# A selective scan whose dx is formed one stage earlier and whose skip term is added by TensorE

**Profiler page.** How to read it: one execution, slowest core, us unless ns; L and a number is a source line. 1 busy time by engine, 2 the same in 40 slices (tenths; PEclk the granted TensorE clock), 3 DMA queues, 4 the chain that set the end, 5 groups by cost and what they waited for, 6 DMA issues and landing times. The chain is left out here.

```text
span 1639.4 us, 26176 instructions
## 1 busy us (share of the span) xinstructions
PE 1213.3 (74%) x7283; PEld 834.3 (51%) x7284; DVE 1081.1 (66%) x2624; ACT 775.1 (47%) x2016; POOL 813.4 (50%) x746
## 2 busy tenths in 40 slices
PE   3568899988998758886579927999998438622763
PEld 1125555555554525665546616887877125611542
DVE  5759999898997636664633375566665877667223
ACT  5567777767775236663123324555664125200321
POOL 3009998998997136663167622333332640101774
PEclk9789999999999859997579967899996659655896
DMA  4023333333231300000521210000000020300115
GB/s 139 8 86 116 123 122 119 132 122 127 117 125 55 98 26 2 0 0 18 201 38 50 43 55 1 1 0 0 0 1 1 1 52 0 104 0 2 52 51 132
DMA packets 47059, 95.06 MB, mean 58 GB/s; under 512 B 5154, under 2 KB 34338, under 8 KB 41858
## 3 DMA queue, kind: packets, MB, share of 16 engines
q1 hardware_dynamic: 33218, 79.05, 13.7%
q0 software_dynamic: 5312, 10.89, 2.8%
q10 hardware_dynamic: 8448, 4.20, 0.8%
HBM read 79.77 MB, written 14.35 MB: 57 GB/s over the span
## 5 line engine op out<-in xcount | busy, mean ns | idle before, releaser
L718 POOL TENSOR_TENSOR rec_hc<-rec_hst,scan_cb 128x1024 f32<-128x1024 f32 x128 | 301.9, 2358 | 37.0 <-DVE rec_hst L666 31.6
L573 PE MATMUL ps<-rec_hc,wts 128*128 128x512 f32 x512 | 253.7, 619 | 29.2 <-POOL rec_hc L718 17.6
L664 DVE TENSOR_TENSOR_SCAN rec_hst<-ps,rec_uL 128x512 f32<-128x512 f32 x128 | 155.4, 1214 | 30.9 <-ACT rec_decR L629 17.0
L563 PEld LDWEIGHTS ps<-rec_diag,rec_dxT 128*128 128x128 f32 x1024 | 135.4, 195 | 76.6 <-issue 66.1
L1285 PE MATMUL ps<-lstm_h,wts 128*128 (+1 forms) x1024 | 148.5, 294 | 11.1 <-DVE lstm_h L1473 10.5
L1285 PEld LDWEIGHTS ps<-lstm_h,wts 128*128 128x128 f32 x1024 | 139.6, 209 | 26.2 <-issue 14.1
L666 DVE TENSOR_TENSOR_SCAN rec_hst<-rec_decR,ps 128x512 f32<-128x512 f32 x128 | 152.9, 1194 | 0.0
L563 PE MATMUL ps<-rec_diag,rec_dxT 128*128 128x128 f32 x1024 | 139.0, 279 | 13.1 <-ACT rec_diag L622 11.0
L573 PEld LDWEIGHTS ps<-rec_hc,wts 128*128 128x128 f32 x512 | 88.0, 192 | 104.7 <-issue 63.8
L629 ACT ACTIVATE ps<-scan_delta,scan_negA 128x252 f32 (+1 forms) x256 | 110.3, 462 | 65.1 <-DVE rec_hst L666 65.1
L207 POOL TENSOR_TENSOR n_rstd<-n_a,neghalf 128x8 f32<-128x8 f32 x24 | 40.6, 1693 | 190.5 <-DVE n_a L165 190.5
(11 more groups left out here) (382 smaller groups left out, 2815.8 us busy)
## 6 DMA issues: line engine op xcount, KB each, us to landing
scan_cb<-bc_rows SPq DMA_DIRECT2D x32, 1024.0 KB, 4.6
scan_bb<-b_left SPq DMA_DIRECT2D x32, 512.0 KB, 3.6
sw_w<-in_w SPq DMA_DIRECT2D x2, 2048.0 KB
wts<-in_packed SPq DMA_DIRECT2D x1, 2548.0 KB, 11.6
X<-in_x SPq DMA_DIRECT2D x4, 512.0 KB, 5.6
ctxT<-in_ctxT SPq DMA_DIRECT2D x1, 2048.0 KB, 8.5
results<-zero SPq DMA_DIRECT2D x8, 256.0 KB, 7.7
sw_b<-in_b SPq DMA_DIRECT2D x1, 2048.0 KB
```

The costliest lines, as they stand in the source:

```text
L563: ins = pe.matmul(bank_u[n % SR][:, at:at + P], dxT[:, r, j, h * P:(h + 1) * P], diag[:, n % SR, j, :], start=True, stop=True, skip_group_ ...
L573: ins = pe.matmul(bank_y[h], g.ident, hc[:, n % LR, h, :], start=(n == 0), stop=(n == NS - 1))
L664: ve.tensor_tensor_scan(hst[:, n % LR, 0, :], decL[n % SR], uL[:, n % SR].rearrange("p h t -> p (h t)"), 0.0, ALU.mult, ALU.add)
L718: pool.tensor_tensor(sides(hc[:, n % LR]), hst[:, n % LR].rearrange("p a (h t) -> p a h t", h=H), row, ALU.mult).then_inc(hcready, 1)
```

**Starting point.**

| | before |
|---|---|
| median of 3 runs, us | 1641.79 (1641.45 to 1642.94) |
| the profiled execution, us | 1640.64 |
| its span, us | 1639.4 |
| mean granted clock of TensorE | 0.854 |
| busy PE / DVE / ACT / POOL, us | 1213.3 / 1081.1 / 775.1 / 813.4 |
| DMA queue 1, share of 16 engines | 13.7% |

**Reference program.**

```python
xs = jax.nn.silu(xc.transpose(0, 2, 1))
delta = jax.nn.softplus(xs @ wd1.T @ wd2.T + wd2_b)
A = -jnp.exp(A_log)
Bm = xs @ wb.T
Cm = xs @ wc.T
def step(h, inp):
    d_l, b_l, c_l, x_l = inp
    h = jnp.exp(d_l[:, :, None] * A) * h + (d_l * x_l)[:, :, None] * b_l[:, None, :]
    y_l = jnp.einsum('ben,bn->be', h, c_l)
    return (h, y_l)
...
y = ys.transpose(1, 0, 2)
y = y + xs * W_D
```

**Modification.** dx is no longer a tile of its own. Each finished chunk of xs is written to DRAM during the projection; in the delta stage GpSimd multiplies delta into xs in place for chunks 0 to 6, and for chunk 7 at the start of the recurrence. The right half of a chunk's dx is copied to a small tile dxR by a DMA ahead of the transposes. xs of each chunk is read back from DRAM into xr, and TensorE adds W_D xs to the sum through a diagonal after the last state. ScalarE copies y from PSUM to xs behind its work for state 3 of the next chunk. ScalarE's copy of the turned half moves from state 9 to state 11.

```diff
--- before.py
+++ after.py
@@ -273,11 +273,14 @@
         GS = 4
         LEFT = CH // 2
         RIGHT = (CH - LEFT) // P
-        dx = sb("dx", [P, 2, H, CH])
+        dx = xs
+        dxR = sb("dxR", [P, H, CH - LEFT])
         cb = sb("cb", [P, 2, GS, CH])
         bb = sb("bb", [P, 2, GS, LEFT])
         bT = sb("bT", [P, NC * RIGHT * NS])
         c_in, b_in = [sem(f"c_in{k}") for k in range(2)], [sem(f"b_in{k}") for k in range(2)]
+
+        spilled = sem("spilled")
 
         def load_b(sp, k):
 
@@ -304,6 +307,12 @@
             chain = sem2("chain")
             by_batch = lambda t: t.rearrange("p (b s) -> p b s", s=S)
             with nc.Block() as block:
+
+                @block.sync
+                def _(sp):
+                    for c in range(NC):
+                        sp.wait_ge(silu, c + 3)
+                        sp.dma_start(g.xs_dram[c], xs[:, :, c * CH:(c + 1) * CH]).then_inc(spilled, 16)
 
                 @block.tensor
                 def _(pe):
@@ -505,8 +514,21 @@
                 @block.gpsimd
                 def _(pool):
 
+                    pool.wait_ge(spilled, 16 * NC)
+                    pool.wait_ge(bc, 2)
                     pool.wait_ge(dl, 3)
-                    pool.tensor_tensor(dx[:, 0], delta[:, :, 0:CH], xs[:, :, 0:CH], ALU.mult)
+                    pool.tensor_tensor(dxR[:], delta[:, :, LEFT:CH], xs[:, :, LEFT:CH], ALU.mult).then_inc(dx0, 1)
+                    pool.wait_ge(dx0, 1)
+
+                    def step(c, r, last):
+                        if last:
+                            return
+                        cs = bass.ts(c, CH)
+                        pool.wait_ge(dl, c + 3)
+                        alone(pool)
+                        pool.tensor_tensor(dx[:, :, cs], delta[:, :, cs], xs[:, :, cs], ALU.mult)
+
+                    paired(pool, step)
 
 
         with ExitStack() as c2:
@@ -520,10 +542,14 @@
             decR = sb2("decR", [P, SR, H * LEFT])
             diag = sb2("diag", [P, SR, RIGHT, P])
             dxT = sb2("dxT", [P, 2, RIGHT, H * P])
+            xr = sb2("xr", [P, 2, H, CH])
+            x_in = [sem2(f"x_in{k}") for k in range(2)]
+            skip = sb2("skip", [P, H, P])
+            skipped = sem2("skipped")
             dxL = g.bank[0][:, 0:H * MINE].rearrange("p (h t) -> p h t", h=H)
             bank_t, bank_u, decL, bank_y = g.bank[1], g.bank[2:4], g.bank[4:6], g.bank[6:8]
-            decay, spread, uright, uready, upool, hready, hcready, summed, dxr, dxl, turned, tcopied, zeroed, yout = (
-                sem2(n) for n in ("decay", "spread", "uright", "uready", "upool", "hready", "hcready", "summed", "dxr", "dxl", "turned", "tcopied", "zeroed", "yout"))
+            decay, spread, uright, uready, upool, hready, hcready, summed, dx_last, staged, dxl, turned, tcopied, zeroed, yout = (
+                sem2(n) for n in ("decay", "spread", "uright", "uready", "upool", "hready", "hcready", "summed", "dx_last", "staged", "dxl", "turned", "tcopied", "zeroed", "yout"))
             later = lambda t: t.rearrange("p (b s) -> p b s", s=S)[:, :, 1:S]
             of_half = lambda t, h: later(t[:, h * LEFT:(h + 1) * LEFT])
             sides = lambda t: t.rearrange("p h (a t) -> p a h t", a=2)
@@ -534,13 +560,28 @@
                 if n % GS == 0:
                     eng.wait_ge(arrived[n // GS % 2], c * 32 + (n // (2 * GS) * 16 + 16))
 
-            AHEAD, TURN_AT = 2, 9
+            AHEAD, TURN_AT, OUT_AT = 2, 9, 3
             with nc.Block() as block:
 
                 @block.sync
                 def _(sp):
+                    def load_x(c):
+
+                        sp.dma_start(xr[:, c % 2], g.xs_dram[c]).then_inc(x_in[c % 2], 16)
+
+                    for c in range(2):
+                        load_x(c)
                     for k in range(2, NC * GS):
                         done = GS * (k - 1)
+                        if k % GS == 2 and k // GS < NC - 1:
+                            if k // GS == NC - 2:
+                                sp.wait_ge(dx_last, 1)
+                            sp.wait_ge(turned, k // GS + 1)
+                            at = (k // GS + 1) * CH + LEFT
+                            sp.dma_start(dxR[:], dx[:, :, at:at + CH - LEFT]).then_inc(staged, 16)
+                        if k % GS == 2 and GS < k < GS * (NC - 1):
+                            sp.wait_ge(yout, k // GS + 1)
+                            load_x(k // GS + 1)
                         sp.wait_ge(uready, done)
                         sp.wait_ge(upool, done)
                         load_b(sp, k)
@@ -564,49 +605,59 @@
                                                 start=True, stop=True, skip_group_check=True)
                         ins.then_inc(uright, 1)
 
-                    def sum_up(c, n):
+                    def sum_up(c, r, n):
 
                         if n == 0:
                             pe.wait_ge(yout, c + 1)
                         pe.wait_ge(hcready, c * NS + (n + 1 + LR))
                         for h in range(H):
-                            ins = pe.matmul(bank_y[h], g.ident, hc[:, n % LR, h, :], start=(n == 0), stop=(n == NS - 1))
+                            ins = pe.matmul(bank_y[h], g.ident, hc[:, n % LR, h, :], start=(n == 0), stop=False)
+                        if n == NS - 1:
+                            pe.wait_ge(x_in[r], c // 2 * 16 + 16 if type(c) is int else (c - r) * 8 + 16)
+                            for h in range(H):
+                                ins = pe.matmul(bank_y[h], skip[:, h, :], xr[:, r, h, :], start=False, stop=True)
                         ins.then_inc(summed, 1)
 
                     def turn(c, r):
 
-                        pe.wait_ge(dxr, c + 1)
                         for j in range(RIGHT):
                             for h in range(H):
                                 at = (j * H + h) * P
-                                ins = pe.transpose(bank_t[:, at:at + P], dx[:, r, h, LEFT + j * P:LEFT + (j + 1) * P], g.ident)
+                                ins = pe.transpose(bank_t[:, at:at + P], dxR[:, h, j * P:(j + 1) * P], g.ident)
                         ins.then_inc(turned, 1)
 
                     def step(c, r, last):
                         for n in range(AHEAD, NS):
                             right(c, r, n)
-                            sum_up(c, n - AHEAD)
+                            sum_up(c, r, n - AHEAD)
                             if not last and n == TURN_AT:
+                                pe.wait_ge(staged, c * 16 + 16)
                                 turn(c + 1, 1 - r)
                         for n in range(AHEAD):
                             if not last:
                                 right(c + 1, 1 - r, n)
-                            sum_up(c, NS - AHEAD + n)
+                            sum_up(c, r, NS - AHEAD + n)
 
                     turn(0, 0)
                     for n in range(AHEAD):
                         right(0, 0, n)
+                    pe.wait_ge(skipped, 1)
                     paired(pe, step)
 
                 @block.scalar
                 def _(act):
                     act.sem_inc(uright, SR)
+                    act.sem_inc(yout, 1)
                     act.preload_act_table(ACT.Exp)
 
                     def take_left(c, r):
 
-                        act.wait_ge(dxr, c + 1)
-                        act.activation(dxL, dx[:, r, :, 0:MINE], ACT.Copy).then_inc(dxl, 1)
+                        act.activation(dxL, dx[:, :, bass.ds(c * CH, MINE)], ACT.Copy).then_inc(dxl, 1)
+
+                    def read_out(c):
+
+                        act.wait_ge(summed, c * NS + (NS + LR))
+                        act.activation(xs[:, :, bass.ts(c, CH)], g.ps[:, 6:8, :], ACT.Copy).then_inc(yout, 1)
 
                     def take_turned(c, r):
                         act.wait_ge(turned, c + 1)
@@ -615,6 +666,8 @@
                     def step(c, r, last):
                         for n in range(NS):
                             if n == NS - 1 and not last:
+                                if type(c) is int and c == NC - 2:
+                                    act.wait_ge(dx_last, 1)
                                 act.wait_ge(uready, c * NS + NS)
                                 take_left(c + 1, 1 - r)
                             act.wait_ge(uright, c * NS + (n + 1))
@@ -629,21 +682,31 @@
                                     ins = act.activation(of_half(out, h), later(delta[:, h, bass.ds(c * CH + side * LEFT, LEFT)]),
                                                          ACT.Exp, scale=negA[:, h * NS + n:h * NS + n + 1])
                             ins.then_inc(decay, 1)
-                            if not last and n == TURN_AT:
+                            if not last and n == TURN_AT + 2:
                                 take_turned(c + 1, 1 - r)
+                            if n == OUT_AT and not (type(c) is int and c == 0):
+                                read_out(c - 1)
 
                     take_left(0, 0)
```

(41 more changed lines are left out.)

**Predicted.** GpSimd was taken to bound the scan's last stage: 7 x 5.9 = 41 us to win, less 7 us for chunk-start waits and 3 us for start and end, makes 31 us. Predicted 1611 us, range 1602 to 1624.

**Outcome.** Change in run time: -1.6%.

The changed kernel took 1616.52 us (median of 4 runs, 1611.45 to 1621.57), before it was 1642.37 us (also 4 runs, one more than on the page before): 25.9 us less, ratio 0.9838, 95% interval 0.9803 to 0.9873. The profiled execution after took 1621.57 us, its span is 1620.3 us; it is the longest of the four.

The account below looks back on a forecast made before the run.

Parts of the forecast that it names:

- said to set the pace: Scan's last stage: GpSimd takes 2.36 us for the C multiply plus 0.46 for u per state, 45.1 us for 16 states.
- near rival: TensorE in the scan's last stage: 1.88 + 1.05 us less 0.16 overlap, some 2.77 us a state.
- The dx multiply: GpSimd, once per chunk: 2.36 us, to move into the delta stage or under the first states.
- The gap after the turn: GpSimd: 3.22 us in the chunk shown, where ScalarE stood 4.74 us for TensorE's transposes; to go with ScalarE's later copy.
- The 5.9 us to be won per chunk: GpSimd's 51.0 us chunk spacing beyond 45.1 us of state work; all of it was said to go.
- The bound of 7 x 5.9 = 41 us: Most the change could save over seven chunks in the scan's last stage, before anything is given back.
- The third part: GpSimd's 1.23 us gap in each chunk after VectorE's read-out; said to go.
- this give-back: 1 us per chunk, 7 us, returned because TensorE waits at each chunk's start for ScalarE's read-out.
- the 3 set aside for them: 3 us returned for the two diagonals at the start, and the product and read-out at the end.
- The way to the slower side: TensorE at half clock after chunk-start waits: two slow states in 7 chunks return 39 us, time 1650 us; slower 0.04.
- The sum was 31 us less: Whole kernel: 41 us bound less 10 us given back makes 31 us saved, 1611 us.

**Why the prediction was right, and where its sum was off.**

The main cause: GpSimd sets the pace of the recurrence, and the change took two things out of its path, the dx multiply of each chunk and the gap behind ScalarE's copy of the turned half. GpSimd was busy 12.9 us less there and idle 15.4 us less, together the 28.3 us by which the recurrence became shorter. Taken one at a time and put beside the 407.7 us that the recurrence took before:

| kernel | recurrence, us | GpSimd busy | GpSimd idle | time, us |
|---|---|---|---|---|
| before | 407.7 | 370.6 | 37.1 | 1643.13 |
| only the copy moved to state 11 | 392.2 | 370.8 | 21.4 | 1624.54 |
| only dx in the delta stage | 389.0 | 357.4 | 31.6 | 1624.82 |
| both, read-out left on VectorE | 378.0 | 357.6 | 20.4 | 1613.57 |
| dx and ScalarE's read-out, copy at state 9 | 392.2 | 357.3 | 34.9 | 1623.46 |
| the whole change | 379.4 | 357.7 | 21.7 | 1616.52 |

(Recurrence, busy and idle are from one trace each, the times are medians; idle is the width less the busy time. The last row was timed beside a kernel before of 1642.37 us, the others beside 1643.13.)

- GpSimd was said to set the pace, at 2.82 us a state or 45.1 us a chunk, with TensorE a near rival at 2.77 us: right. GpSimd's dx multiplies stood 51.0 us apart before; after, its gaps at the chunk starts stand 46.8 us apart on average, which is its own work of 45.1 us, the gap of about 1.25 us and half a microsecond more.
- The dx multiply, 2.36 us in each of 7 chunks, was said to leave GpSimd's path: right. GpSimd was busy 12.9 us less in the recurrence; seven multiplies less the one that stays at its start make 6 x 2.36 = 14.2 us. The delta stage, where they went, hid them: from the projection to the recurrence the kernel took 81.1 us in place of 80.4. The one that stays fell into GpSimd's wait for its first scan, 3.71 us with the read-out put back on VectorE and 6.01 us before.
- VectorE did not slow beside them. Its step that runs mostly while GpSimd multiplies, the clamp that reads PSUM and writes dl_xb, took 746 ns in the median with the multiplies beside it and 746 without. The Trainium skill ("SBUF — State Buffer", summary of rules for kernel authors) says that, where VectorE runs in a two-port mode, or has two SBUF inputs while GpSimd reads SBUF, the second of the two to issue is blocked until the first is done. This step takes its data from PSUM, and the trace agrees in that nothing was blocked.
- The gap after the turn, put down to ScalarE standing 4.74 us for the transposes, was said to go with the copy two states later: right. Moved alone, that copy brought 1643.13 to 1624.54 us; put back alone in the changed kernel, it brought gaps of 1.64 to 1.95 us back, and 12.8 us to the recurrence. After the whole change no wait of ScalarE for the transposes is recorded, where seven of 27.2 us in all had been. ScalarE waits at its place in the program, and the decays of the next state stand behind it; VectorE's scan waits for these, and GpSimd for the scan. The Trainium skill ("PSUM — Partial Sum Buffer", engine vs sequencer instructions) calls ScalarE's queue a strict FIFO; the trace before agrees, as the next diagonal, at 303.49 us, starts only behind the copy that had been waiting. The chain in the kernel before, from the copy at 303.00 us, for which ScalarE had stood 4.74 us, to GpSimd's product at 308.20 us, 3.22 us late (start us, us, [idle before <-releaser]):

```profile
303.49 0.68 ACT L622 ACTIVATE rec_diag<-wts,scan_bT 128x128 f32<-128x128 f32 x2
...
304.87 0.89 ACT L629 ACTIVATE rec_decR<-scan_delta,scan_negA 128x252 f32 x2
...
305.79 1.22 DVE L664 TENSOR_TENSOR_SCAN rec_hst<-ps,rec_uL 128x512 f32<-128x512 f32 x1 [3.06 <-ACT rec_decR L629]
...
306.93 1.19 DVE L666 TENSOR_TENSOR_SCAN rec_hst<-rec_decR,ps 128x512 f32<-128x512 f32 x1
```

- The 5.9 us to be won per chunk were told as 2.36 us for the multiply, 3.22 for the gap after the turn and 1.23 for the one behind the read-out. These make 6.8, because 3.22 us is one of three long gaps; the other four were 1.69 or 1.70 us. Over the seven chunks the means are 2.36, 2.36 and 1.20 us, and their sum is the 5.9 us. The bound of 7 x 5.9 = 41 us, taken from the spacing of the multiplies, was right all the same.
- Two of its parts are not independent: dx alone took 18.7 us from the recurrence, the copy alone 15.5, both together 29.7 and not 34.2. Before, the multiply left TensorE idle 2.15 us in each chunk; in three of the seven chunks the matmuls behind that pause ran near half clock, and there the gap after the turn was 3.2 to 3.3 us in place of 1.7. Either edit removes that excess, 4.7 us in all and about the 4.5 us that are missing, and it can be won once.
- The third part was said to go with VectorE's read-out, with 1 us per chunk given back for TensorE's wait behind ScalarE's: this give-back, 7 us in all, was too small. The gap at a chunk's start was 1.15 to 1.23 us behind VectorE's read-out and is 1.19 to 1.27 behind ScalarE's, 8.7 us over seven chunks; ScalarE's copy itself took 1.00 us, as estimated, and TensorE stood 1.33 us for it. Handing over the two PSUM banks cost the same here on either engine. Of the 12.7 us by which the recurrence fell short of the bound (41 less 28.3), these gaps are 8.7, other short waits of GpSimd 1.4 more than before, and its later start on the first product 0.7; some 2 us are not assigned.
- With VectorE's read-out put back in the changed kernel the recurrence took 378.0 us in place of 379.4, and the stretch from there to the next stage's first matmul 498.8 - 493.7 = 5.1 us in place of 503.8 - 497.4 = 6.4. This third part of the change cost 1.4 + 1.3 = 2.7 us in these traces and won nothing. Its two ends took some 2 us of the 3 set aside for them: GpSimd waited 4.37 us in place of 3.71 for its first product, and the end cost the 1.3 us.
- The way to the slower side, TensorE falling to half clock behind its new wait at each chunk's start, did not come about: it stood 1.3 us there, the granted clock of the recurrence was 0.99, and it had been 0.98.
- The sum was 31 us less, measured were 25.9 between the medians. The two traces lie 19.1 us apart (1639.4 to 1620.3), though the recurrence gave 28.3: the traced run of the changed kernel was its longest. Most of the difference is in the attention stage that follows the scan, which the change does not touch. From the start of its first to its last normalised tile it took 154.1 us in the trace before and 160.5 us after, and 151.5, 157.3, 151.5 and 155.6 us in the variants (the copy put back, the copy alone, the read-out put back, dx alone). These lengths follow TensorE's granted clock in the same stretch: 0.96 before and 0.90 after, and 0.98, 0.94, 0.99 and 0.95. This stage alone thus moves single traces by 9 us; the runs of the changed kernel spread over 10 (1611.45 to 1621.57). Why the clock differs there from one execution to the next stays open.

**What to carry to other kernels.**

Where one engine sets the pace, count its busy and its idle time in the stage apart: a change that takes work off it and a change that moves a wait of another engine were worth about the same here, and the second was one constant. An engine that waits at a fixed place of its program holds back all that stands behind it, so put a wait for a slow chain (a transpose, then a copy) as late as its consumer allows. Moving the read-out to another engine gained nothing here, because the same wait for the same PSUM banks stayed in front of the next sum.

**What was not expected of the hardware.**

The same pause of TensorE did not always cost its clock. In the kernel before it stood 2.15 us after each dx multiply; the four matmuls behind the pause took 1.98 or 1.99 us in four of the seven chunks, at a granted clock of 1.00, and 3.34 to 3.63 us in the other three, at 0.55 to 0.58, near the lower level of 1.2 GHz. The gap of GpSimd after the turn followed suit, 1.69 or 1.70 us in the first kind and 3.22 to 3.27 us in the second. What sets the two kinds apart is not shown. One chunk of each kind in the timeline of the kernel before, matmuls and gap (start us, us, [idle before <-releaser]):

```profile
194.33 1.98 PE L573 MATMUL ps<-rec_hc,wts 128*128 128x512 f32 x4 [2.15 <-POOL rec_hc L718]
...
204.72 2.36 POOL L718 TENSOR_TENSOR rec_hc<-rec_hst,scan_cb 128x1024 f32<-128x1024 f32 x1 [1.70 <-DVE rec_hst L666]
...
244.53 3.34 PE L573 MATMUL ps<-rec_hc,wts 128*128 128x512 f32 x4 [2.15 <-POOL rec_hc L718]
...
256.48 2.37 POOL L718 TENSOR_TENSOR rec_hc<-rec_hst,scan_cb 128x1024 f32<-128x1024 f32 x1 [3.25 <-DVE rec_hst L666]
```
